# Row maxima by padded transposes, a tail in rounds of three chunks, lambda and gate inside the key loop

**Trace summary.** How to read it: one execution, slowest core, us unless ns; L and a number is a source line. 1 busy time by engine, 2 the same in 40 slices (tenths; PEclk the granted TensorE clock), 3 DMA queues, 4 the chain that set the end, 5 groups by cost and what they waited for, 6 DMA issues and landing times.

```text
span 172.0 us, 3388 instructions
## 1 busy us (share of the span) xinstructions
PE 161.5 (94%) x1360; PEld 133.2 (77%) x1360; DVE 113.1 (66%) x191; ACT 88.8 (52%) x158; POOL 115.1 (67%) x78
## 2 busy tenths in 40 slices
PE   7499999989999999999999989997988999999993
PEld 7377799978888888888676873386887888888883
DVE  1479498777786787787953559989544545444442
ACT  3276544347777777867857156050172295444440
POOL 1227999409800499999999599977921059999800
PEclk9879999999999999999999999999999999999999
DMA  5980069899999999107004900000191396000001
GB/s 159 321 328 1 4 122 200 175 210 223 200 244 220 302 413 427 63 0 248 0 4 149 325 22 0 0 0 0 36 404 51 136 355 246 0 0 0 0 0 34
DMA packets 6436, 24.18 MB, mean 141 GB/s; under 512 B 1298, under 2 KB 1810, under 8 KB 4628
## 3 DMA queue, kind: packets, MB, share of 16 engines
q1 hardware_dynamic: 5876, 22.91, 43.7%
q10 hardware_dynamic: 544, 1.05, 1.8%
HBM read 17.53 MB, written 0.13 MB: 103 GB/s over the span
## 4 chain that ended last, share of the span: by engine, by line
PE 74%; DVE 10%; DMA 6%; POOL 4%; ACT 3%; issue 2%; DVEq 0%; POOLq 0%
PE ps L573 28%; PE ps L669 9%; PE ps L646 8%; PE ps L683 7%; PE ps L862 7%; PE ps L780 4%; DMA ctx_raw<-in_ctxT 3%; PE ps L800 3%; DMA gate_up<-in_wgu 3%; DVE junk L1001 3%; PE ps L846 2%; PE ps L655 2%; DVE part_max L970 1%; POOL gate_up_lo L501 1%; POOL prod L525 1%
## 5 line engine op out<-in xcount | busy, mean ns | idle before, releaser
L970 DVE TENSOR_REDUCE part_max<-ps 128x1 f32<-128x1024 f32 x32 | 37.9, 1220 | 11.5 <-PE ps L646 11.5
L354 ACT ACTIVATE probs<-ps 128x512 f32<-128x512 f32 x64 | 35.6, 596 | 13.7 <-PE ps L669 13.5
L501 POOL TENSOR_TENSOR gate_up_lo<-gate_up,gate_up_hi 128x1024 fp32r<-128x1024 f32 x16 | 37.7, 2380 | 0.3
L506 POOL TENSOR_TENSOR down_lo<-down,down_hi 128x1024 fp32r<-128x1024 f32 x8 | 19.0, 2391 | 10.3 <-DVE th L1152 9.8
L683 PE MATMUL ps<-probs,vals 128*32 128x128 f32 x512 | 20.8, 276 | 0.1
L683 PEld LDWEIGHTS ps<-probs,vals 128*32 128x32 f32 x512 | 14.9, 109 | 2.1 <-ACT probs L354 0.3
L1151 DVE SCALAR_TENSOR_TENSOR th<-th,ps 128x512 f32<-128x512 f32 x8 | 5.5, 689 | 16.2 <-ACT th L418 16.2
L627 PE MATMUL ps<-cs 128*128 128x128 f32 x114 | 14.7, 276 | 0.0
L627 PEld LDWEIGHTS ps<-cs 128*128 128x128 f32 x114 | 13.8, 192 | 0.7 <-issue 0.7
L418 ACT ACTIVATE th<-ps,half_rstd 128x512 f32<-128x512 f32 x8 | 5.5, 690 | 16.0 <-PE ps L573 16.0
L458 POOL TENSOR_SCALAR kstack_b<-mask_u,cs 2x2048 fp32r<-2x2048 uint8 x4 | 8.3, 2063 | 6.8 <-PE ps L573 6.5
(11 more groups left out here) (192 smaller groups left out, 350.8 us busy)
## 6 DMA issues: line engine op xcount, KB each, us to landing
gate_up<-in_wgu SPq DMA_DIRECT2D x8, 1024.0 KB, 8.0
down<-in_wdn SPq DMA_DIRECT2D x8, 512.0 KB, 4.7
kstack_a<-k_hi SPq DMA_DIRECT2D x8, 256.0 KB, 4.4
kstack_b<-k_hi SPq DMA_DIRECT2D x8, 256.0 KB, 5.2
ctx_raw<-in_ctxT ACTq DMA_DIRECT2D x2, 512.0 KB, 6.9
ctx_raw<-in_ctxT SPq DMA_DIRECT2D x2, 512.0 KB, 8.4
kstack_a<-k_lo SPq DMA_DIRECT2D x4, 256.0 KB, 4.7
kstack_b<-k_lo SPq DMA_DIRECT2D x4, 256.0 KB, 5.0
```

What stands on the lines that cost most here:

```text
L354: nc.scalar.activation(probs[g % PT][:], ps[:, 4 + g % 2, :], ACT.Exp).then_inc(expd, 1)
L501: nc.gpsimd.tensor_tensor(gu_lo[e][:, kc, :], gu_w[e][:, kc, :], gu_hi[e][:, kc, :].bitcast(F32), ALU.subtract).then_inc(gu_lo_done, 1)
L506: nc.gpsimd.tensor_tensor(dn_lo[e][:], dn_w[e][:], dn_hi[e][:].bitcast(F32), ALU.subtract).then_inc(dn_lo_done, 1)
L970: nc.vector.tensor_reduce(part_max[:, a:a + 1], ps[:, 2 * (a % 2):2 * (a % 2) + 2, :], AX.XY, ALU.max).then_inc(piece_max, 1)
```

**Old kernel.**

| what | value |
|---|---|
| median of 3 runs | 173.01 us (172.57 to 173.31) |
| the profiled execution's own time | 173.94 us |
| its span in the trace | 172.0 us |
| granted TensorE clock, mean | 0.99 of full speed |
| TensorE busy | 161.5 us (94%) |
| VectorE busy | 113.1 us (66%) |
| ScalarE busy | 88.8 us (52%) |
| GpSimd busy | 115.1 us (67%) |

**Reference program.**

```python
attn = jnp.einsum('blhd,bmhd->bhlm', q, k) * scale      # 16 heads of 16, 128 queries, 2048 keys
attn = jnp.where(memory_mask[:, None, None, :], attn, -jnp.inf)
attn = jax.nn.softmax(attn, axis=-1)
out = jnp.einsum('bhlm,bmhd->blhd', attn, v).reshape(B, L, C) @ wo.T
gate = jax.nn.sigmoid(x @ wg.T)
x = x + gate * out
...
lam = jnp.exp(jnp.sum(lq1 * lk1)) - jnp.exp(jnp.sum(lq2 * lk2)) + LAM_INIT   # second part
```

**Patch.** Four things are edited. The row maxima of a pair are written into column 96 of two zeroed 128x97 tiles and turned by two transposes against the identity, where two matmuls with a one-column stationary operand and the negated identity stood; the sign moves into ScalarE's copy. The last twelve chunks go in four rounds of three, with a third score bank (bank 1, a bank of the maximum pieces), and the weighing lags three chunks there. The second key sum moves from before the last scores to after them, and ScalarE keeps the first heads after its last exponential. VectorE's gate and lambda arithmetic moves from behind the last maximum piece to behind pieces 7 and 9.

```diff
-                    last = nc.tensor.matmul(ps[ONES_ROW:ONES_ROW + 1, max_bank(p), j * T:(j + 1) * T],
-                                            row_max[:, 2 * p + j:2 * p + j + 1], nident, start=True, stop=True)
+                    last = nc.tensor.transpose(ps[0:ONES_ROW + 1, max_bank(p), j * T:(j + 1) * T], row_max[:, j, :],
+                                               ident)
...
+        def score_bank(g):
+            return 4 + g % 2 if g < TAIL else (4, 5, 1)[(g - TAIL) % 3]
...
-                if g >= 2:
+                if 2 <= g < TAIL + 2:
                     pe.wait_ge(expd, g - 1)
+                if g == TAIL + 2:
+                    pe.wait_ge(piece_max, NPIECE)
+                if g > TAIL + 2:
+                    pe.wait_ge(expd, g - 2)
...
+            for r in range(ROUNDS):
+                g, a = 4 * r, 6 + 2 * r
+                score(g)
+                score(g + 1)
+                max_piece(a)
+                max_piece(a + 1)
+                score(g + 2)
+                score(g + 3)
+                if r % 2 == 1:
+                    turn_max((r + 1) // 2)
+                weigh_until(max(0, g - LAG), g + 4 - LAG)
+
+            done = TAIL - LAG
+            for g in range(TAIL, CHUNKS, 3):
                 if g == CHUNKS - 6:
                     pe.wait_ge(piece_max, NPIECE)
                     pe.wait_ge(acc_kept, 1)
                     sum_keys(0, 4).then_inc(z_ready, 1)
-                if g == CHUNKS - 4:
+                if g == CHUNKS - 3:
                     turn_heads(0)
+                for n in range(3):
+                    score(g + n)
+                if g == TAIL:
+                    turn_max(PAIRS - 1)
+                weigh_until(done, g)
+                done = g
+            pe.wait_ge(acc_kept, 2)
+            sum_keys(4, 7)
+            weigh_until(done, CHUNKS)
...
             for a in range(NPIECE):
                 reduce_piece(a)
+                if a == 7:
+                    dve.wait_ge(g_kept, 1)
+                    link(nc.vector.tensor_scalar(gate[:], gate[:], 0.5, 0.5, ALU.mult, ALU.add))
+                if a == 9:
+                    dve.wait_ge(ld["small"], 48)
+                    for n in range(2):
+                        nc.vector.tensor_tensor_reduce(out=junk[:, n * D2:(n + 1) * D2], in0=lam_s[:, 2 * n, :],
...
-            dve.wait_ge(g_kept, 1)
-            link(nc.vector.tensor_scalar(gate[:], gate[:], 0.5, 0.5, ALU.mult, ALU.add))
-
-            dve.wait_ge(ld["small"], 48)
-            for n in range(2):
-                nc.vector.tensor_tensor_reduce(out=junk[:, n * D2:(n + 1) * D2], in0=lam_s[:, 2 * n, :],
...
             dve.wait_ge(weighed, CHUNKS - 8)
             nc.vector.tensor_copy(acc_s[:, 4:7, :], ps[:, 7, 0:3 * T].rearrange("p (c t) -> p c t", c=3)).then_inc(acc_kept, 1)
             normalise(0)
```

More of the change, by code:

```diff
@@ L46 @@
 PT = 6
-BATCHES = (4,) * 13 + (2,) * 6
+ROUNDS = 13
+TAIL = 4 * ROUNDS
 LAG = 2
@@ L63 @@
 C_ID = 8
-C_NEG = C_ID + P
-C_SEL = C_NEG + P
+C_SEL = C_ID + P
 C_TRI = C_SEL + 64
@@ L82, in constants @@
     c[:, C_ID:C_ID + P] = np.eye(P)
-    c[:, C_NEG:C_NEG + P] = -np.eye(P)
     q = np.arange(P)
@@ L133, in perceiver_layer @@
         cs = sb("cs", [P, C_ALL])
-        ident, nident = cs[:, C_ID:C_ID + P], cs[:, C_NEG:C_NEG + P]
+        ident = cs[:, C_ID:C_ID + P]
         nw = sb("nw", [P, KC])
@@ L147, in perceiver_layer @@
         gate = sb("gate", [P, C])
-        part_max, row_max = sb("part_max", [P, NPIECE]), sb("row_max", [P, NH])
+        part_max, row_max = sb("part_max", [P, NPIECE]), sb("row_max", [P, 2, ONES_ROW + 1])
         acc_s = sb("acc_s", [P, PAIRS, T])
@@ L184, in perceiver_layer @@
         vproj, v_kept = sem("v_projected"), sem("v_kept")
-        v_pads = sem("v_pads")
+        v_pads, max_pads = sem("v_pads"), sem("row_max_pads")
         kst_const = sem("kstack_constant_rows")
@@ L331, in keep_max @@
                                      ps[ONES_ROW:ONES_ROW + 1, max_bank(p), 0:2 * T].rearrange("o (j t) -> o j t", j=2),
-                                     ACT.Copy).then_inc(mx_kept, 1)
+                                     ACT.Copy, scale=-1.0).then_inc(mx_kept, 1)
             act.wait_ge(ctx_lo_done, KC * KCH)
@@ L348, in _ @@
             for g in range(CHUNKS):
-                if g == CHUNKS - 2:
-                    keep_heads(0)
                 act.wait_ge(scored, g + 1)
@@ L353, in _ @@
                     act.wait_ge(weighed, g - PT + 1)
-                nc.scalar.activation(probs[g % PT][:], ps[:, 4 + g % 2, :], ACT.Exp).then_inc(expd, 1)
+                nc.scalar.activation(probs[g % PT][:], ps[:, score_bank(g), :], ACT.Exp).then_inc(expd, 1)
                 if g % 8 == 6 and g // 8 + 1 < PAIRS:
                     keep_max(g // 8 + 1)
+            keep_heads(0)
             act.wait_ge(lam_in, 2)
@@ L448, in _ @@
             nc.gpsimd.memset(power[:], -0.5).then_inc(warm_in, 1)
+            nc.gpsimd.memset(row_max[:], 0.0).then_inc(max_pads, 1)
             pool.wait_ge(warm_in, 2)
@@ L668, in score @@
                     kb = 2 * c + n
-                    last = nc.tensor.matmul(ps[:, 4 + g % 2, n * 2 * T:(n + 1) * 2 * T],
+                    last = nc.tensor.matmul(ps[:, score_bank(g), n * 2 * T:(n + 1) * 2 * T],
                                             stack(p)[0:KROWS, kb * P:(kb + 1) * P], qstack[0:KROWS, p, :, :],
@@ L718, in sum_keys @@
                 for p in range(first, end):
-                    last = nc.tensor.matmul(ps[:, p // 4, p % 4 * 64:(p % 4 + 1) * 64], acc_s[:, p, :],
+                    last = nc.tensor.matmul(ps[:, 0, p * 64:(p + 1) * 64], acc_s[:, p, :],
                                             cs[:, C_SEL:C_SEL + 64], start=True, stop=True)
@@ L726, in turn_heads, with weigh_until @@
                                     ident).then_inc(oT_ready, 1)
-            g, a, done = 0, 6, 0
-            for size in BATCHES:
+            def weigh_until(first, end):
+                for g in range(first, end):
+                    weigh(g)
+            for r in range(ROUNDS):
[11 more added lines that the diff above has]
+            for g in range(TAIL, CHUNKS, 3):
                 if g == CHUNKS - 6:
@@ L972, in reduce_piece @@
                 if a % 2 == 1:
+                    p, j = divmod(a // 2, 2)
                     dve.wait_ge(piece_max, a + 1)
-                    nc.vector.tensor_scalar(row_max[:, a // 2:a // 2 + 1], part_max[:, a - 1:a], part_max[:, a:a + 1],
+                    if p == 0:
+                        dve.wait_ge(max_pads, 1)
+                    if p >= 1:
+                        dve.wait_ge(mx_turned, p)
+                    nc.vector.tensor_scalar(row_max[:, j, ONES_ROW:ONES_ROW + 1], part_max[:, a - 1:a], part_max[:, a:a + 1],
                                             FLOOR, ALU.max, ALU.max).then_inc(rowmax, 1)
@@ L979, in normalise @@
                 dve.wait_ge(z_ready, half + 1)
-                z = ps[:, half, 0:C].rearrange("p (h w) -> p h w", h=8)
+                z = ps[:, 0, half * C:(half + 1) * C].rearrange("p (h w) -> p h w", h=8)
                 link(nc.vector.tensor_scalar(den[:, hs], z[:, :, HD], 1e-30, None, ALU.max))
@@ L992, in _ @@
                 reduce_piece(a)
+                if a == 7:
[5 more added lines that the diff above has]
+                        nc.vector.tensor_tensor_reduce(out=junk[:, n * D2:(n + 1) * D2], in0=lam_s[:, 2 * n, :],
+                                                       in1=lam_s[:, 2 * n + 1, :], scale=1.0, scalar=0.0, op0=ALU.mult,
+                                                       op1=ALU.add, accum_out=lsum[:, n:n + 1]).then_inc(lam_in, 1)
                 if a == 23:
@@ L995, in _ @@
                     nc.vector.tensor_copy(acc_s[:, 0:4, :], ps[:, 6, :].rearrange("p (c t) -> p c t", c=4)).then_inc(acc_kept, 1)
-            dve.wait_ge(g_kept, 1)
-            link(nc.vector.tensor_scalar(gate[:], gate[:], 0.5, 0.5, ALU.mult, ALU.add))
-            dve.wait_ge(ld["small"], 48)
-            for n in range(2):
-                nc.vector.tensor_tensor_reduce(out=junk[:, n * D2:(n + 1) * D2], in0=lam_s[:, 2 * n, :],
-                                               in1=lam_s[:, 2 * n + 1, :], scale=1.0, scalar=0.0, op0=ALU.mult,
-                                               op1=ALU.add, accum_out=lsum[:, n:n + 1]).then_inc(lam_in, 1)
             dve.wait_ge(weighed, CHUNKS - 8)
```

**Forecast.** TensorE was taken to bound the key loop; 1.4 us from turns and 1.1 us from the tail make 2.5 us, cut by GpSimd to about 1.9: 173.0 - 1.9 = 171.1 us, range 170.3 to 172.6.

**Outcome.** Change in run time: -0.46%.

The changed kernel takes 172.70 us (median of 12 runs, 171.63 to 173.27) against 173.28 us for the kernel before on the same chip (12 runs, 172.46 to 174.05). The ratio is 0.9954 with a 95% interval of 0.9932 to 0.9976: faster by 0.8 us by the ratio, with 0.4 to 1.2 us in the interval (the two medians differ by 0.58 us). The forecast was 171.1 us, range 170.3 to 172.6.

The account below looks back on a forecast made before the run.

Parts of the forecast that it names:

- The turns: Key loop, TensorE: turning a pair's row maxima costs 0.39 us, falls by 0.2 us each, about 1.4 us for seven.
- The tail: Last chunks: earlier normalising of first heads, less TensorE idling and an earlier last weighing save an estimated 1.1 us.
- The lambda sums in the loop: VectorE's sums moved into the key loop: a stall was doubted because GpSimd is mostly idle there.
- the strongest way to the other side: Key loop: lambda sums keep 2.4 us each, maxima come late, TensorE stalls about 3.3 us; about 173.8 us; slower 0.09.
- GpSimd's limit: Behind the loop: GpSimd, which waited only 1.97 us, is still busy, so about 1.9 us of 2.5 us remain.
- The sum: Whole kernel: turns and tail together give 2.5 us, of which about 1.9 us remain after GpSimd.

Follow-up runs that it names:

- the second set: The changed kernel run again, unaltered, beside a kernel before of 173.11 us: 172.12 us, ratio 0.9955 (0.9931 to 0.9979).

**Why the prediction was wrong.**

Main cause of what was measured: the padded transposes earn all of the gain that the runs resolve. With the turns alone changed the kernel ran at 0.9957 of before (0.9927 to 0.9988), with the whole change at 0.9954 (0.9932 to 0.9976). The other two parts add nothing to the time: the lambda sums inside the loop stall TensorE for about 0.4 us, and the tail, the last twelve chunks, takes 11.01 us in rounds of three, against 11.43 and 11.08 us in two traces of before and 10.79 us with the turns alone.

**The turns: 1.4 us forecast, right in sum.** A turn of one pair's row maxima was said to cost 0.39 us and to fall by 0.2, seven times. In the loop it fell by less: a round with a turn went from 3.51 to 3.35 us, six times. What makes up for it was not in the sum: the way from the first maximum piece to the first score fell by 0.5 us, since the first turn stands there alone (0.53 to 0.22 us) and the piece behind it no longer waits. With the turns alone the loop, from its first score to the last twelve chunks, took 41.69 instead of 42.69 and 42.70 us, so both stretches together lose 1.5 us. The size of the sum is thus partly luck. The Trainium skill, TensorE: Matmul & The Clock Gate, section "Terms", says that weight loads and matmuls have a transpose mode that is four times as fast for FP32; the trace agrees in direction only, with 0.53 against 0.22 us for a pair of turns by themselves, which is 2.4 times.

**The tail: 1.1 us forecast, wrong.** This is the step that failed first: it gained 0.07 to 0.42 us. The forecast took the lambda sums behind the last piece as 2.4 us each, and the 0.42 us that TensorE waited for the first heads as their price. The length of the second sum and the wait belonged to that one execution: in a second trace of the kernel before the sums took 2.22 and 0.16 us and TensorE did not wait, and the stretch was 0.35 us shorter. A third bank does not help past that, because the first heads still are turned ahead of the last three scores: the turn waits for VectorE, which waits for the weighing of chunk 55, and TensorE stands for 0.88 us. The forecast had named this wait and put no price on it. Before that TensorE stands 0.38 us for the last row of maxima. The rounds of three were not run by themselves, but two variants differ in them alone: with the turns and the rounds of three, gate and lambda back at the end, the kernel ran at 0.9934 of before (0.9907 to 0.9961), with the turns only at 0.9957 (0.9927 to 0.9988). The intervals overlap, and in single traces the tail is 0.22 us longer with the rounds of three (11.01 against 10.79 us), so no gain of theirs is shown.

**The lambda sums in the loop: no cost forecast, wrong.** The stall was named as the strongest way to the other side, at 3.3 us, and set aside because GpSimd was said to be mostly idle there. It was not yet: its last constant row ran until 46.12 us (until 46.91 in the trace of before, where it could have been read), the first sum (44.56) lasted until then, and the round took 3.71 us. Behind piece 13, where GpSimd waits for a load, the two sums took 0.16 us each and the round 3.35 us.

**GpSimd's limit: right in kind, wrong in size and form.** The forecast had 2.5 us of gain cut to 1.9 by GpSimd, which had waited 1.97 us ahead of its reciprocal root. GpSimd does bind, but sooner. What is held is VectorE's centring of the first sum, an instruction ahead of the root, and there the first trace of before had 0.99 us to spare. The centring took 0.42 us when GpSimd's splits of expert weights had ended, and 1.10, 1.15, 1.48 and 1.80 us in four traces in which they had not, ending 0.28 to 0.29 us behind GpSimd each time. In the three of these without added work the root started 37.1 to 37.2 us after GpSimd's cast of the second attention's weights, from which on it works without a gap to the end of the splits. That cast starts 30.5 to 32.4 us after the first maximum piece, from one execution to the next, and waits for a load in all of these traces but the changed kernel's own two. The Trainium skill, SBUF — State Buffer, section "SBUF: two separate sides", says that an instruction of VectorE in a two-port mode, or with two SBUF inputs against one of GpSimd that reads SBUF, and that one of GpSimd exclude each other for the whole instruction, and that the one that starts first has its way. The traces agree for the centring and the lambda sums, which have two SBUF inputs, while VectorE's maxima from PSUM kept their 1.22 us.

With that cast at 32.0 us the root can come at 69.2 us after the first piece, an estimate from 32.0 + 37.15, and the changed kernel needs 68.9. So the hold takes about 0.25 us in such an execution. Two runs fit that: with one split of 2.36 us less on GpSimd ahead of the root the kernel took 172.18 us, 0.2 us less by the ratios, and with one cast of 1.0 us more 173.50 us, which gave the gain of 0.8 us back. The same limit can explain why the variants measure alike: in the traces with a held centring and no added work the root came 69.2 to 69.4 us after the first piece (69.37 with the turns alone, 69.22 with the whole change and the lambda sums behind piece 13). What a variant saves in the loop beyond that is lost again at the centring in such executions. Whether a shorter loop pays once GpSimd has less to do was not run.

**The sum.** By the traces the turns give 1.5 us, the tail 0.07 to 0.42, and the stall takes 0.4 back. So the changed kernel's way from the first piece to the root is 1.1 to 1.5 us shorter than that of before, less up to 0.25 us of hold, where 2.5 us and after GpSimd's cut 1.9 were forecast; the timed runs give 0.8 us (0.4 to 1.2). Of the absolute miss of 1.6 us 0.27 is the kernel before, 173.28 in the later runs against the 173.01 us that the forecast started from. The last 0.1 to 0.7 us between traces and runs stay open in part. Both traces of the changed kernel fell into executions below its median, with the load early. And in every set of runs the executions with a mean granted clock of 0.99 or less took longer, by their median, than those with 1.00: in the second set the changed kernel's median is 171.82 us in the nine runs at 1.00 and 172.95 in the three others, and at 1.00 the kernel before has 173.00 us (27 runs) and the turns alone 171.88 (six runs). Compared there the gain is 1.1 to 1.2 us, in few runs and on one chip.

**What to carry to other kernels.**

Before a wait or a slow instruction of one trace is priced as a cost that a change removes, see what it waits for: an instruction that lasts until another engine's ends has no duration of its own, and a second trace may show a tenth of it. When one engine's instructions hold another's like this, moving small work is worth what the other engine does at the new place, so put it where that engine is waiting for a load: the two sums took 0.16 us each there. And where another engine's work starts from a load and not from the loop, write down when it ends on the loop's own clock: that is the most that a faster loop can gain.

**What was not expected of the hardware.**

An instruction of VectorE on eight columns took 2.42 us instead of 0.23, with one SBUF input and a scalar; whether it ran in a two-port mode the trace does not show. By the profile it started 0.04 us before GpSimd's next split (129.91 against 129.95, an estimate: the half of 4.71 us after 127.59), and it still ended only with that split, at 132.33 against 132.30. Which of the two comes first is thus not to be read from the starts that the profile shows.

When GpSimd's instructions follow each other without a gap, a VectorE instruction that arrives during one can be held for the whole of the next as well (2.29 and then 2.40 us for two sums in one trace of before), or go ahead at the boundary (2.22 and then 0.16 us in the other). The same two instructions thus took 4.6 or 2.3 us in the same kernel. What decides at the boundary is not shown.
